# Row maxima of one head in four from differences of scores, keys in a ring of chunks, diagonal masks added on VectorE

## The chip, the cores and the metric

The kernel runs on one core of a Trainium2 chip. The metric is the device time of one execution in microseconds; lower is better. Engines are named as in the profile: PE (TensorE), VectorE (DVE), ScalarE (ACT), POOL (GpSimd) and SP (SyncE, which here only issues DMAs).

## What is computed

One transformer layer in float32 on 4096 tokens of width 256: layer norm, attention, residual, layer norm, mixture of experts, residual.

```python
x = x + attention(layernorm(x))     # 16 heads of width 16
x = x + moe(layernorm(x))           # 64 experts, 8 a token, and a shared one

attn = einsum('bhqd,bhkd->bhqk', q, k) * scale
bias = -slopes[:, None, None] * abs(d)          # d = key position - query position
bias = where(d < 0, -inf, bias)                 # a query sees its own and later keys
out  = softmax(attn + bias) @ v
```

The router takes the sigmoid of 64 logits, the best 4 of 8 groups and the best 8 experts of these; each expert takes at most 256 tokens.

## The kernel before

The program has four parts in time. **`project`** makes queries, keys and values of 8 blocks of 512 tokens and stores them in DRAM, queries and keys split in a high and a low part. **`attend_and_route`** does attention and, filled in between, the routing of the block before. **`experts`** and **`add_up`** follow.

*Units, chunks, steps, tiles.* A unit u is one block of 512 queries and one group of 4 heads, 32 units in all, four to a block. It sees `n_chunks(u) = 8 - u//4` chunks of 512 keys, chunk r=0 being the diagonal one. A chunk has four steps of 128 keys. In a step PE scores the 128 keys of four heads against 512 queries into two PSUM `pair` tiles (`score_pair`, L947, two heads each); ScalarE takes their exp into `probs` (L1111); PE multiplies the `probs` of the step before by `vals` into `mix` (L971). In the first four steps of a unit, those of its diagonal chunk, the pairs and the mix are 128 to 512 queries wide (L953 adds their masks), and 512 in all others.

*Maxima ahead.* The exps need each query's maximum over all of its keys, subtracted by rows of the matmul. So a unit's scores are computed a second time and earlier, with the queries on the partitions: a tile is 128 queries x 512 keys of one head, 16 tiles a chunk. PE scores it into one of three PSUM banks (`ring`, `RING = 3`, L918), and VectorE reduces it to a column of `maxima` (`max_tile`, L1248). Tile k waits for the maximum of tile k-3. The tiles of unit u+1, and the first of them four steps (`AHEAD`) before unit u+1 begins, are spread over the steps of unit u, four to a step or somewhat fewer where the number of chunks falls. In diagonal tiles two more matmuls with `masks` and `eye` (L923) put -1e30 on hidden keys, and a tile has 512, 384, 256 or 128 columns. The maxima of unit 0 are taken ahead of all steps (the **lead**), two heads at a time in `pair` (L918 and L923 with `pair`, VectorE L1475).

*The order.* Each engine's instructions are written out by hand. In a step PE has: tile 1, tile 2, fills, pair 0, tile 3, pair 1, tile 4, mix of the step before. Fills are single products of the router, turned mixes, and the rows of the maxima. VectorE has four maxima, and between them the router's ticks (`route`) for the block before. ScalarE has fills' copies, then two exps.

*Keys.* `keys` holds two units, each with 4096 key columns. A chunk is loaded by six DMAs on SP (`load_keys`, L820) when the chunk that lay in its place has been scored for the last time. Constant rows (positions and head markers) are loaded once for each of the two places (`load_key_rows`, L848). SP also issues values, queries, the maxima's rows (`keep_top`) and, at the start of a block, `load_x` of the block before (L844), which waits until that block's `base` is stored.

*POOL.* For each block it adds x to the projected attention (L1213, two instructions, each waits for `x_tile` and for ScalarE's copy L1142), then counts, base (L1229, L1232), and 32 indirect scatters of token rows to the experts' slots (L1237). The statistics of the second layer norm on VectorE (L1321) wait for the add. For the last block VectorE does the add (L1315), in the routing tail after all steps.

## Time and profile before

| | us |
|---|---|
| three runs | 2427.11, 2437.07, 2439.99 |
| median | 2437.07 |
| the profiled execution: time | 2438.54 |
| the profiled execution: span | 2436.8 |

Busy in that span: PE 2130.8 us (87%), VectorE 1666.9 (68%), ScalarE 1267.5 (52%), POOL 594.3 (24%). The mean granted clock of PE is 0.926 of full speed.

In time: `project` to about 120 us, the lead to 211, steps to about 2029, routing tail to 2118, experts and the sum after that. A row of the trace names the line of the kernel, the engine, what is written and what is read. "PEld" is PE loading weights. Where one row carries several instructions of a kind that follow each other, "x4" gives their number and the duration covers them all. In brackets stands the idle time of the engine before the row, and what ended it.

### The profile page before, as it was taken

The page shows a single profiled execution, that of the slowest core. Times are in us where ns is not written, and L with a number is a line of the kernel's source. Part 1 is how long each engine was busy: PE and PEld are TensorE (multiplying, and loading weights), DVE is VectorE, ACT ScalarE, POOL GpSimd, SP SyncE. Part 2 cuts the span into 40 slices and gives each one's busy share as a digit, 9 for nine tenths or more (in the row PEclk, how much of TensorE's full clock was granted, in tenths as well). Part 3 has the DMA queues.
Part 4 walks back from the last instruction along what each step waited for, and adds up shares of the span by engine and source line. Part 5 has one row for each costly group of instructions (what it writes and reads, how often), then busy time and mean ns, then how long its engine had stood idle before and what let it go on. Part 6 is the DMA issues. An engine that isn't in the chain of part 4 may idle for free. (4 is left out here: it accounts for less than half of the span.)

```text
span 2436.8 us, 37559 instructions
## 1 busy us (share of the span) xinstructions
PE 2130.8 (87%) x13854; PEld 1091.7 (45%) x13854; DVE 1666.9 (68%) x3388; ACT 1267.5 (52%) x1640; POOL 594.3 (24%) x579
## 2 busy tenths in 40 slices
PE   7858999999999999999999999999998885287880
PEld 4524344344444444444444444444444454266660
DVE  4578988887888888888788878777765645122221
ACT  2202766776666666666666666665564542032230
POOL 2400010112000032000400041024032236567772
PEclk9955999999999999999999998998998977699995
DMA  6872344445222242222322132222221206199987
GB/s 217 307 150 65 121 132 129 126 136 161 67 55 62 56 119 85 62 61 57 101 64 60 52 93 63 52 62 75 54 77 45 76 14 228 56 203 228 185 149 232
DMA packets 213820, 264.30 MB, mean 108 GB/s; under 512 B 37562, under 2 KB 138596, under 8 KB 213544
## 3 DMA queue, kind: packets, MB, share of 16 engines
q1 hardware_dynamic: 173672, 202.34, 29.3%
q0 software_dynamic: 38288, 54.87, 9.8%
q10 hardware_dynamic: 1680, 4.72, 0.5%
q8 instruction: 110, 1.80, 0.3%
q14 instruction: 70, 0.57, 0.1%
HBM read 174.98 MB, written 119.47 MB: 121 GB/s over the span
## 5 line engine op out<-in xcount | busy, mean ns | idle before, releaser
L1248 DVE TENSOR_REDUCE maxima<-ring 128x1 f32<-128x512 f32 (+3 forms) x2176 | 1279.2, 638 | 341.8 <-PE ring L918 178.3
L1111 ACT ACTIVATE probs<-pair 128x1024 f32<-128x1024 f32 (+3 forms) x1152 | 1043.6, 952 | 364.4 <-PE pair L947 286.1
L918 PE MATMUL ring<-keys,queries 50*128 50x512 f32 (+3 forms) x2176 | 775.2, 465 | 53.2 <-DVE maxima L1248 28.2
L918 PEld LDWEIGHTS ring<-keys,queries 50*128 50x128 f32 x2176 | 324.8, 189 | 661.4 <-DVE maxima L1248 511.6
L971 PE MATMUL mix<-probs,vals 128*32 128x512 f32 (+3 forms) x4608 | 586.0, 581 | 0.0
L947 PE MATMUL pair<-queries,keys 58*128 58x512 f32 (+3 forms) x2304 | 561.9, 429 | 18.0 <-ACT gate_up L1152 9.5
L947 PEld LDWEIGHTS pair<-queries,keys 58*128 58x128 f32 x2304 | 295.7, 191 | 106.4 <-issue 33.2
L1237 POOL DMA_INDIRECT slots<-rows,index x256 | 251.2, 981 | 156.7 <-DVE index L1451 79.9
L1223 POOL TENSOR_TENSOR total_in<-total,chosen 128x64 f32<-128x64 f32 x8 | 2.8, 353 | 972.4 <-DVE chosen L1414 972.4
L1641 POOL DMA_INDIRECT acc<-ye,slot_n x128 | 197.5, 1543 | 86.5 <-ACT ye L1599 54.7
L971 PEld LDWEIGHTS mix<-probs,vals 128*32 128x32 f32 x4608 | 91.4, 108 | 129.1 <-issue 106.7
L1561 PE MATMUL pair<-slot_t,weights 128*128 128x256 f32 x512 | 130.0, 400 | 0.0
L1614 DVE COPY slot_t<-pair 128x512 f32<-128x512 f32 x64 | 44.2, 691 | 119.6 <-PE pair L1549 119.6
L1196 POOL DMA_DIRECT2D slots<-empty x64 | 34.9, 545 | 358.9 <-PE pair L947 251.8
L1549 PE MATMUL pair<-ident,slot_n 128*128 128x128 f32 x256 | 42.6, 292 | 82.9 <-DMA slot_n<-slots 82.6
L923 PE MATMUL ring<-eye,masks 64*128 64x64 bf16 x992 | 109.0, 202 | 0.0
L1561 PEld LDWEIGHTS pair<-slot_t,weights 128*128 128x128 f32 x512 | 98.2, 202 | 12.4 <-issue 0.3
L1119 ACT COPY top_out<-pair 8x512 f32<-8x512 f32 x32 | 18.4, 575 | 163.5 <-PE pair L981 163.5
L1621 DVE TENSOR_TENSOR xhid<-pair,xsilu 128x256 f32<-128x256 f32 x64 | 27.2, 425 | 103.7 <-ACT xsilu L1591 103.7
L1599 ACT ACTIVATE ye<-ring,slot_n 128x256 f32<-128x256 f32 x128 | 53.7, 470 | 82.3 <-DMA acc<-ye,slot_n 71.2
L918 PE MATMUL pair<-keys,queries 50*128 50x512 f32 (+3 forms) x128 | 49.5, 769 | 43.7 <-DMA keys<-qk_parts 23.1
L1475 DVE TENSOR_REDUCE maxima<-pair 128x2 f32<-128x1024 f32 (+3 forms) x64 | 69.7, 1168 | 24.3 <-PE pair L923 24.0
(153 smaller groups left out, 1523.7 us busy)
## 6 DMA issues: line engine op xcount, KB each, us to landing
keys<-qk_parts SPq DMA_DIRECT2D x864, 64.0 KB, 2.4
vals<-v_padded SPq DMA_DIRECT2D x144, 256.0 KB, 2.9
weights<-in_experts SPq DMA_DIRECT2D x64, 384.0 KB, 6.7
slots<-empty POOLq DMA_DIRECT2D x64, 324.0 KB, 2.9
slot_n<-slots SPq DMA_DIRECT2D x64, 324.0 KB, 3.7
qk_parts<-parts SPq DMA_DIRECT2D x32, 512.0 KB, 2.9
queries<-qk_parts SPq DMA_DIRECT2D x192, 64.0 KB
v_padded<-vpad SPq DMA_DIRECT2D x8, 1024.0 KB, 5.0
```

The source lines that it names most:

```text
L918: last = nc.tensor.matmul(into[:, 0:QB - hidden], queries[rows, u % QUERIES_KEPT, l, n * P:(n + 1) * P], keys[rows, u % 2, l, key_slot(u, ...
L923: last = nc.tensor.matmul(into[:, c * HALF:(c + 1) * HALF], masks[half:half + HALF, c, :], eye[half:half + HALF, :], start=False, stop=Tru ...
L947: last = nc.tensor.matmul(into[:, a, 0:n], keys[rows, u % 2, l, first:first + P], queries[rows, u % QUERIES_KEPT, l, 0:n], start=True, sto ...
L971: last = nc.tensor.matmul(mix[VW * j:VW * (j + 1), 0:n], vals[:, at, k % TB, VW * j:VW * (j + 1)], probs[:, i % PROBS, j, 0:n], start=(i = ...
L1111: nc.scalar.activation(probs[:, i % PROBS, 2 * l:2 * l + 2, 0:n], pair_of(("scores", u, i, l))[:, :, 0:n], ACT.Exp).then_inc(pair_taken, 1)
L1237: nc.gpsimd.indirect_dma_start(slots_d, bass.IndirectOffsetOnAxis(ap=index8[:, n, k:k + 1], axis=0), rows[:, b % 2, n, :], None, bounds_ch ...
L1248: nc.vector.tensor_reduce(maxima[:, n, j:j + 1, r], tile_bank(v, t)[:, 0:QB - hidden], AX.X, ALU.max).then_inc(tiles_maxed, 1)
L1475: nc.vector.tensor_reduce(maxima[:, n, j:j + 2, r], pair[t // 2 % 2][:, :, 0:QB - hidden], AX.X, ALU.max).then_inc(tiles_maxed, 2)
L1561: last = nc.tensor.matmul(pair[e % 2][:, 1, k * CAP:(k + 1) * CAP], weights[:, e % W_KEPT, first:first + FE], slot_t[:, e % 2, c, :], star ...
L1599: nc.scalar.activation(ye[:, e % 4, s, :], ring[:, e % 2, s * D:(s + 1) * D], ACT.Copy, scale=slot_n[:, e % LOADS, s, W_COL + e:W_COL + e ...
L1614: nc.vector.tensor_copy(slot_t[:, e % 2].rearrange("p c s -> p (c s)"), pair[e % 2][:, 0, :]).then_inc(slot_copied, 1)
L1641: nc.gpsimd.indirect_dma_start(acc_d[a], bass.IndirectOffsetOnAxis(ap=slot_n[:, e % LOADS, s, ID_COL:ID_COL + 1].bitcast(I32), axis=0), ye ...
```

## The change

1. **Fused head.** In every chunk with r > 0 of units 1 to 31, one head of four (`fused_head`: 2 in even units, 3 in odd ones) has its maxima in another way. `project` also stores the differences between the first and the second 256 keys of each block, for that head (`diffs`, two parts). PE scores the tile in two matmuls of 256 columns, one with `diffs` (L977) and one with the second 256 keys (L978). ScalarE takes relu of the first into `risen` (L1179), 420 times in all. VectorE adds `risen` to the second and takes the maximum in one `tensor_tensor_reduce` (L1346): max(a, b) = relu(a - b) + b. The order of the heads in a chunk is such that this tile is the second of each step.
2. **Diagonal masks.** The tiles' mask matmuls (992 in the ring, 32 in the lead) go; VectorE adds a table `diagonal` and takes the maximum in one `tensor_tensor_reduce` (L1337). The lead's paired reductions of r = 0 become single ones. The masks of the pairs stay.
3. **Key ring.** `keys` is a ring of 11 chunks (`K_KEPT`). A chunk is loaded by eight DMAs (two for positions are new), and three more for `diffs` where r > 0; head markers are loaded once.
4. **x on POOL.** The loads of `x_tile` move from SP to POOL, behind the first 8 scatters of a block, and POOL's add moves between the second and the third 8 scatters of the block before. The weights' buffer has 34 places instead of 32.

```diff
+def fused_head(u):
+    return 2 + u % 2
+K_KEPT = 11
 # project, SP, VectorE and POOL
+                for n in range(2):
+                    wait_apart(sp, apart_low, 2 * b + n + 1, sp_paced)
+                    for odd in range(2):
+                        first = odd * HALF + (fused_head(odd) // 2 * 2 + fused_head(odd) % 2) * HD
+                        sp.dma_start(diffs_d[:, 2 * n + odd, :, bass.ts(b, HQ)].rearrange("s d t -> d s t"),
+                                     apart_parts[first:first + HD, n]).then_inc(apart_stored[n], 16)
+                        nc.vector.tensor_tensor(apart[:, n], whole[:, m, 0:HQ], whole[:, m, HQ:QB],
+                                                ALU.subtract).then_inc(apart_done, 1)
 # SP: load_keys
-                old = key_user_before(u, r)
-                if old:
-                    sp.wait_ge(pair_filled, scores_place(old[0], TB * (old[1] + 1) - 1))
+                if c >= K_KEPT:
+                    v, k = chunks[c - K_KEPT]
+                    sp.wait_ge(pair_filled, scores_place(v, TB * (k + 1) - 1))
...
+                    sp.dma_start(k_to[a * HALF + QK_ROWS:a * HALF + TOP_ROW, c % K_KEPT],
+                                 k_places[a, :, :, bass.ts(r, QB)]).then_inc(k_in[c % K_KEPT], 16)
+                if u and r:
+                    half = fused_head(u) % 2 * HALF
+                    for n, part in enumerate(K_PART):
+                        sp.dma_start(d_to[half + n * HD:half + (n + 1) * HD, c % K_KEPT],
+                                     diffs_d[part, hg, :, bass.ts(qb + r, HQ)]).then_inc(d_in[c % K_KEPT], 16)
 # PE: tile_scores
-                if r == 0:
-                    for c in range(2):
-                        last = nc.tensor.matmul(into[:, c * HALF:(c + 1) * HALF], masks[half:half + HALF, c, :],
-                                                eye[half:half + HALF, :], start=False, stop=True, skip_group_check=True)
+            def fused_scores(u, into, r, n, j):
+                rows, at = slice(j % 2 * HALF, j % 2 * HALF + TOP_ROW), (chunks_before[u] + r) % K_KEPT
+                lhs = queries[rows, u % QUERIES_KEPT, j // 2, n * P:(n + 1) * P]
+                nc.tensor.matmul(into[:, 0:HQ], lhs, diffs[rows, at, :], start=True, stop=True)
+                return nc.tensor.matmul(into[:, HQ:QB], lhs, keys[rows, at, j // 2, HQ:QB], start=True, stop=True,
+                                        skip_group_check=True)
 # ScalarE
+            def rise(v, t):
+                n = fused_place[v, t]
+                act.wait_ge(tile_filled, tile_place(v, t) + 1)
+                if n >= 2:
+                    act.wait_ge(tiles_maxed, n_tiles(0) + tile_place(*fused_tiles[n - 2]) + 1)
+                nc.scalar.activation(risen[:, n % 2], tile_bank(v, t)[:, 0:HQ], ACT.Relu).then_inc(risen_done, 1)
 # VectorE
+            def diagonal_max(n, j, scores):
+                width = QB - n * P
+                return nc.vector.tensor_tensor_reduce(scores, scores, diagonal[:, 0:width], 1.0, LOWEST,
+                                                      ALU.add, ALU.max, maxima[:, n, j:j + 1, 0])
...
+                if is_fused(v, t):
+                    count = fused_place[v, t]
+                    dve.wait_ge(risen_done, count + 1)
+                    lower = tile_bank(v, t)[:, HQ:QB]
+                    nc.vector.tensor_tensor_reduce(lower, risen[:, count % 2], lower, 1.0, LOWEST, ALU.add, ALU.max,
+                                                   maxima[:, n, j:j + 1, r]).then_inc(tiles_maxed, 1)
+                    return
 # POOL
+                scatter(b, 0)
+                if b < NB - 1:
+                    load_x(b + 1)
+                scatter(b, 1)
+                if b < NB - 2:
+                    add_x(b + 1)
+                scatter(b, 2)
+                scatter(b, 3)
```

*How the order moves.* PE, one step of a unit, before. `ring` is written by tiles, `pair` by the pairs, `mix` by the mix:

```order
L918 MATMUL ring<-keys,queries 128x512 x2
L947 MATMUL pair<-queries,keys 128x512 x2
L918 MATMUL ring<-keys,queries 128x512
L947 MATMUL pair<-queries,keys 128x512 x2
L918 MATMUL ring<-keys,queries 128x512
L971 MATMUL mix<-probs,vals 32x128 x4
```

The same step in the changed kernel:

```order
L970 MATMUL ring<-keys,queries 128x512
L977 MATMUL ring<-diffs,queries 128x256
L978 MATMUL ring<-keys,queries 128x256
L1006 MATMUL pair<-queries,keys 128x512 x2
L970 MATMUL ring<-keys,queries 128x512
L1006 MATMUL pair<-queries,keys 128x512 x2
L970 MATMUL ring<-keys,queries 128x512
L1030 MATMUL mix<-probs,vals 32x128 x4
```

The second tile of the step is now two matmuls; the places of all others are as they were.

VectorE in the changed kernel, the end of a diagonal chunk and two steps behind it:

```order
L1337 ISA ring,maxima<-ring,diagonal 128x512
L1337 ISA maxima 128x1
L1337 ISA ring,maxima<-ring,diagonal 128x128
L1337 ISA maxima 128x1
L1337 ISA ring,maxima<-ring,diagonal 128x384
L1337 ISA maxima 128x1
L1337 ISA ring,maxima<-ring,diagonal 128x256
L1337 ISA maxima 128x1
L1353 TENSOR_REDUCE maxima<-ring 128x1
L1346 ISA ring,maxima<-risen,ring 128x256
L1346 ISA maxima 128x1
L1353 TENSOR_REDUCE maxima<-ring 128x1 x3
```

Each `tensor_tensor_reduce` is two instructions, the second of which writes the 128x1 maxima; before, every one of these tiles was one `L1248 TENSOR_REDUCE`.

POOL around the end of one block's routing, before (`slots` is the scatters' target, `acc<-x_tile` the store of base):

```order
L1229 TENSOR_TENSOR x_tile<-x_tile,x 128x512 x2
L1232 DMA acc<-x_tile 128x4x256
L1237 DMA slots<-rows,index 16384x324 x32
L1213 TENSOR_TENSOR x<-x,x_tile 128x512 x2
L1223 TENSOR_TENSOR total_in<-total,chosen 128x64
```

And in the changed kernel:

```order
L1316 TENSOR_TENSOR x_tile<-x_tile,x 128x512 x2
L1319 DMA acc<-x_tile 128x4x256
L1296 DMA slots<-rows,index 16384x324 x8
L1284 DMA x_tile<-in_L_attn_x 128x4x256
L1296 DMA slots<-rows,index 16384x324 x8
L1291 TENSOR_TENSOR x<-x,x_tile 128x512 x2
L1296 DMA slots<-rows,index 16384x324 x16
L1310 TENSOR_TENSOR total_in<-total,chosen 128x64
```

The load and the add of the next block's x stand among the scatters. For the last block the add stays on VectorE, and the load stands behind the first 8 scatters of the block before.

## Rows read from the trace of the kernel before

**Rows 1.** Windows by stage: us; busy PE, PEld, DVE, ACT, POOL; granted clock, DMA, GB/s.
```profile
0.00:120.40 120.40, 96.74 (x334) 59.41 (x334) 57.30 (x152) 32.04 (x54) 44.90 (x41) 0.98 0.75 265
...
211.00:1925.00 1714.00, 1655.28 (x11521) 758.67 (x11520) 1381.99 (x2776) 1102.14 (x1300) 244.49 (x294) 0.97 0.29 82
```

**Rows 2.** Groups by form: count | busy us, mean ns | idle before, what ended it.
```profile
L1248 DVE TENSOR_REDUCE maxima<-ring 128x1 f32<-128x512 f32 x1804 | 1144.5, 684 | 267.3 <-PE ring L918 178.3 <-PE ring L923 84.2 <-issue 1.3
```

**Rows 3.** Timeline of a steady step: start us, duration us, instructions, [idle before <-releaser].
```profile
340.50 2.48 DVE L1248 TENSOR_REDUCE maxima<-ring 128x1 f32<-128x512 f32 x4 [0.22 <-PE ring L918]
...
340.75 1.94 ACT L1111 ACTIVATE probs<-pair 128x1024 f32<-128x1024 f32 x2 [0.77 <-PE pair L947]
341.25 0.18 PEld L918 LDWEIGHTS ring<-keys,queries 50*128 50x128 f32 x1 [0.52 <-DVE maxima L1248]
...
341.68 1.06 PE L971 MATMUL mix<-probs,vals 128*32 128x512 f32 x8
...
343.21 0.69 DVE L1248 TENSOR_REDUCE maxima<-ring 128x1 f32<-128x512 f32 x1 [0.22 <-PE ring L918]
```

**Rows 4.** Timeline of a diagonal step.
```profile
396.15 1.69 DVE L1248 TENSOR_REDUCE maxima<-ring 128x1 f32<-128x512 f32 x4 [1.07 <-PE ring L923]
...
396.89 0.38 PE L918 MATMUL ring<-keys,queries 50*128 50x256 f32 x1
...
397.28 1.07 PE L971 MATMUL mix<-probs,vals 128*32 128x512 f32 x8
...
398.89 0.69 DVE L1248 TENSOR_REDUCE maxima<-ring 128x1 f32<-128x512 f32 x1 [1.06 <-PE ring L923]
```

**Rows 5.** Timeline of VectorE: the first, the third and the last of 69 stretches.
```profile
220.52 5.11 DVE L1248 TENSOR_REDUCE maxima<-ring 128x1 f32<-128x512 f32 x8 [0.16 <-PE ring L918]
...
410.26 7.27 DVE L1248 TENSOR_REDUCE maxima<-ring 128x1 f32<-128x512 f32 x12 [0.18 <-PE ring L918]
...
1652.84 3.68 DVE L1248 TENSOR_REDUCE maxima<-ring 128x1 f32<-128x512 f32 x6 [0.18 <-PE ring L918]
```

**Rows 6.** Groups by form: prices, and two waits.
```profile
L1248 DVE TENSOR_REDUCE maxima<-ring 128x1 f32<-128x256 f32 x124 | 51.8, 418 | 12.7 <-PE ring L923 11.5
L1621 DVE TENSOR_TENSOR xhid<-pair,xsilu 128x256 f32<-128x256 f32 x64 | 27.2, 425 | 103.7 <-ACT xsilu L1591 103.7
L1315 DVE TENSOR_TENSOR x<-x,x_tile 128x512 f32<-128x512 f32 x2 | 1.4, 692 | 5.2 <-ACT x L1142 5.2
L1409 DVE MATCH_VALUE_LOAD struck<-top,allowed 128x8 f32 x32 | 2.6, 81 | 0.1
L1151 ACT ACTIVATE gate_tanh<-pair 128x256 f32<-128x256 f32 x32 | 12.3, 383 | 68.4 <-PE pair L996 61.0 <-DVE hid L1462 7.4
L1321 DVE BATCH_NORM_STATS2 stats<-x 128x6 f32<-128x256 f32 x32 | 11.8, 414 | 14.3 <-POOL x L1213 14.3
L1475 DVE TENSOR_REDUCE maxima<-pair 128x2 f32<-128x1024 f32 x58 | 65.9, 1218 | 23.4 <-PE pair L923 23.2 <-PE pair L918 0.2
```

**Rows 7.** Timeline, 1836 to 1848 us: ScalarE's copy of x, POOL's add, VectorE.
```profile
1836.28 0.59 ACT L1142 COPY x<-pair 128x512 f32<-128x512 f32 x1 [1.14 <-PE pair L996]
...
1845.61 2.50 POOL L1213 TENSOR_TENSOR x<-x,x_tile 128x512 f32<-128x512 f32 x2
1846.92 0.75 DVE L1321 BATCH_NORM_STATS2 stats<-x 128x6 f32<-128x256 f32 x2 [6.41 <-POOL x L1213]
```

**Rows 8.** Timeline of the start and of the tail; one row of DMA issues (KB, us to landing).
```profile
121.27 1.75 SPq L848 DMA_DIRECT2D keys<-k_rows  x2
...
137.29 0.80 PE L918 MATMUL pair<-keys,queries 50*128 50x512 f32 x2 [23.08 <-DMA keys<-qk_parts]
...
2026.48 1.00 POOL L1237 DMA_INDIRECT slots<-rows,index  x1 [0.30 <-issue]
...
2036.47 0.69 DVE L1315 TENSOR_TENSOR x<-x,x_tile 128x512 f32<-128x512 f32 x1 [4.23 <-ACT x L1142]
...
xin<-in_L_attn_x SPq DMA_DIRECT2D x8, 512.0 KB, 5.7
```

More of the change, by code:

```diff
@@ L53 @@
 HALF = P // 2
+HQ = QB // 2
 QK_ROWS = len(Q_PART) * HD
@@ L77 @@
 LOADS = 8
-W_KEPT = 32
+W_KEPT = 34
 W_ROW = 3 * D
@@ L764, in attend_and_route, with scored_tile_of, is_fused @@
     assert len({mixed_tile_of(t) for t in range(TB * HJ)}) == TB * HJ
+    def scored_tile_of(v, t):
+        r, n, j, hidden = mixed_tile_of(t)
+        if r:
+            j = ((1, 2, 3, 0), (0, 3, 2, 1))[v % 2][t % HJ]
+        return r, n, j, hidden
+    def is_fused(v, t):
+        r, n, j, hidden = scored_tile_of(v, t)
+        return r > 0 and j == fused_head(v)
+    fused_tiles = [(v, t) for v in range(1, UNITS) for t in range(n_tiles(v)) if is_fused(v, t)]
+    fused_place = {tile: n for n, tile in enumerate(fused_tiles)}
     def tile_place(v, t):
@@ L1160, in _ @@
                 for i in range(n_steps(u)):
+                    fused = [[tile for tile in part if is_fused(*tile)] for part in parts_at[u, i]]
+                    for tile in fused[0] + fused[1]:
+                        rise(*tile)
                     for extra in extras[u, i]:
@@ L1170, in _ @@
                     exps(u, i, 0)
+                    for tile in fused[2]:
+                        rise(*tile)
                     exps(u, i, 1)
+                    for tile in fused[3]:
+                        rise(*tile)
             take_mix(UNITS - 1)
```

213 lines of the change are left out of this document (125 added, 88 removed).

## The prediction

> **What bounds the kernel now.** The profiled execution took 2438.54 us (span 2436.8); the median of the three runs shown is 2437.07, 1.5 us less. I make the sum against 2438.5. I read busy time by stage first [rows 1]: of 1714 us in the main stage PE is busy 1655 and VectorE 1382, at a granted clock of 0.97, so PE is nearly full and VectorE is not idle enough to ignore. Busy shares don't say which of the two sets a step, so I next read what VectorE waits for ahead of the maxima of full tiles [rows 2]: 178.3 us for scores in the ring and 84.2 us for masks on diagonal scores. Then single steps in the timeline.
>
> A **steady step** [rows 3] is a loop through both engines. VectorE's maximum of the first tile starts at 340.50; the fourth tile's weights go into PE at 341.25, when that first maximum has freed its bank; the mix of the step before starts behind it at 341.68; behind that PE scores the first tile of the next step, whose maximum starts at 343.21. The pieces are 0.75 + 0.43 + 1.53 = 2.71 us. VectorE works 2.48 of these and idles 0.22; ScalarE idles 0.77. The second, third and fourth maxima are not on this loop.
>
> A **diagonal step** [rows 4] is the same loop with mask products on PE: maximum at 396.15, fourth tile at 396.89, mix at 397.28, next maximum at 398.89, that is 0.74 + 0.39 + 1.61 = 2.74. VectorE idles 1.06 of it, since half of its tiles are narrow.
>
> A **VectorE-bound step** is one in which the maxima run without a gap [rows 5]: at 410.26 twelve in 7.27 us, 0.606 each. Such stretches lie in the first steps of a unit, where mix and pair are narrow, and in steps that also carry routing work. In the timeline between 211 and 1925 us I counted 69 stretches of five or more, the first at 220.52 and the last at 1652.84, with 437 maxima together, so about 109 of the tiles that the change touches.
>
> **The change, part by part.** *Fused maxima in steady steps: 0.* The fused tile is always the second of its step. Its maximum gets shorter, but the loop runs through the first, so VectorE's idle time grows from 0.22 and nothing else moves. What covers the added relu is ScalarE's gap of 0.77 [rows 3] against 0.38 for one activation of 128x256 from PSUM [rows 6]; if that gap is gone it costs its 0.3 or so on each exp that follows. PE streams as many columns as before but loads weights once more for each fused tile, in the 0.52 that its loader idles before the fourth tile [rows 3]. Bounds: 0 to +20 (0.1 us, one more load of weights uncovered, on each of some 200 such steps).
>
> *Fused maxima where VectorE is the bound: -16.* Instead of one reduction of 512 columns (0.606 from start to start) there are two instructions, of 256 columns and a read of the accumulator, which the order shows. Nothing before has this pair. The nearest rows [rows 6]: a reduction of 256 columns takes 418 ns, an operation on two sources of 128x256, one in PSUM, 425; two reductions in a row overlap by 0.684 - 0.606 = 0.078, so the first part costs 0.425 - 0.078 = 0.35; the nearest to the read is the 128x8 load of 81 ns. Together 0.43, a saving of 0.18. On 109 tiles that is -19; I take -16, since a stretch that ends in a wait for PE gives some back. From below: -28 (no cost for the read, 0.26 each). From above: at a pair of 0.606 nothing, at one of 0.70 +10 (first rival).
>
> A rule speaks against this part. The Trainium skill, "ScalarE: Activation LUTs", section "Rules for kernel authors", says to give relu, max and add to VectorE and not to ScalarE. With the relu on VectorE the fused tile would cost, as an estimate, 0.43 + 0.35 = 0.78 and this term would be some +19 instead of -16; but the trace shows ScalarE with the idle time and VectorE as the bound in these stretches, so here the row decides against the rule.
>
> *Diagonal masks off PE: -6.* In the loop of [rows 4] mask products stand in two places. Between the fourth tile, of 256 columns, and the mix lie 0.39; the steady step has 0.43 there for 512 columns and no masks, and 256 columns fewer are 0.11 less, so 0.32 is left. Between the mix and the next maximum lie 1.61, in the steady step 1.53. On VectorE the first maximum becomes the operation with the table, and a read: 692 ns for two sources of 512 columns against 684 [rows 2, 6] is the same within 0.01, and the read is 0.08. New loop: 0.745 + 0.09 + 0.32 + 1.53 = 2.685, against 0.745 + 0.39 + 1.61 = 2.745, that is -0.06. A wait of about 1.06 for masks before the full tile marks the steps in which this loop holds: 84.2 / 1.06 = 80 of the 124 diagonal steps [rows 2, 4]. 80 x -0.06 = -5, and the narrow tiles' masks give one more. Bounds: without the read -0.15 a step, -12; at half rate (first rival) +38.
>
> *Routing on POOL: -10.* VectorE's statistics wait 14.3 us in all for POOL's add of x [rows 6]. At 1845.61 [rows 7] the add starts only behind the 32nd scatter, and VectorE waits 6.41 us, with the maxima queued behind it. Now the add comes behind 16 scatters, that is 16 x 1.30 = 21 us sooner by the scatters of [rows 8]; what is late next is ScalarE's copy of x, done at 1836.87, 8.7 us before the add [rows 7]. The other 16 scatters then wait for that copy, and their reader is far off. Bounds -14 to 0; I take -10, since a step that waits for VectorE elsewhere gives some back.
>
> *The last block's x: +5.* Its load leaves SP for POOL and stands there behind eight scatters, the first at 2026.48, each 1.00 and 0.30 to the next [rows 8]: it is issued at 2036.9 or so. A load of this size takes 5.7 us to land [rows 8], so x is there at 2042.6, where VectorE's add now starts at 2036.47 [rows 8]: 6 us late. Behind it is the chain of the last block's routing, which ends in POOL's last scatters; I take 5. Bounds 0 (the scatters of the block before hold POOL long enough) to +9.
>
> *Start: -1.* Ahead of queries and keys SP issues two loads of key rows in 1.75 us; PE then waits 23.08 for keys [rows 8]. These loads go, and a chunk needs two small ones more: -4, as their issue and the share of the DMA engines that 640 KB take come off the wait. The lead is bound by VectorE, whose paired reductions wait 23.4 us in all and then run 65.9 [rows 6]: eight of them (1218 ns for two tiles) become sixteen single ones of up to 0.69, each with a read, +3. Bounds -6 to +4.
>
> *Projections: +0.5.* Two subtractions and two masks more a block on VectorE, two on POOL, four stores: there VectorE is busy 57 of 120 us and POOL 45, and PE 97 covers them [rows 1]. Only the last block's stores end later. Bounds 0 to +4.
>
> *Keys in a ring: 0.* A chunk's slot comes free when its last pair is scored, four steps before the tiles that need it, some 10.8 us by [rows 3]. A chunk has up to twelve loads on SP; at 0.88 each, as two loads take in [rows 8], these are 10.5 us. If it isn't enough, PE would wait for keys; I put that into the range's upper end.
>
> Sum: 0 - 16 - 6 - 10 + 5 - 1 + 0.5 + 0 = -27.5. **2411 us**, 1.1% less; from the runs' median it would be 2409.5.
>
> **The rivals.** *The two-part instruction is dear: slower.* It reads two streams, writes one back into the bank it reads, and is followed by a read. The columns of a reduction cost (684 - 418) / 256 = 1.04 ns each [rows 2, 6]; at twice that, a 512-column one takes 0.53 more and a diagonal step 2.685 + 0.53 = 3.215, +0.47 on 80 steps, +38; the fused pair 0.43 + 0.27 = 0.70, +0.09 on 109 tiles, +10; the lead +8. With the other terms (-10 + 5 - 1 + 0.5) this gives +50.5, 2489. It decides against the change from a fused pair above 0.606 us and a diagonal surcharge above 0.15. For it: no row shows such a write into PSUM. Against it: the 425 ns row with one source in PSUM shows no such halving. The Trainium skill, "Vector Engine (DVE) Microarchitecture Reference", section "Points that are easy to get wrong", states that an instruction of this shape halves its rate when both sources are wider than bf16 and in SBUF; here one is in PSUM. Chance 0.10.
>
> *The relu is on the path: slower.* Where ScalarE has no gap, in the 129 steps that also carry a product of the router (98) or a turned mix (31) by the program's tables, each fused tile's relu (0.38) holds up an exp, and with it a mix: +49, which gives 2438.5 + 49 - 27.5 = 2460. It decides where ScalarE idles under 0.38 in a step; [rows 3] speaks against it. Chance 0.05.
>
> *No change.* The stretches without a gap turn out bound by PE as soon as VectorE is faster, and the routing's chain is late elsewhere: -2 of the fused term, -3 of the diagonal one and -3 of POOL's, with +5, leave 2435.5. For it: PE is busy 1655 of 1714 us [rows 1]. Chance 0.17.
>
> *The loop opens: much faster.* If the loop of [rows 3] can slide so that VectorE's shorter maxima count in steady steps too, these fall to what VectorE and PE need, some 2.46: -0.24 on some 195 steps, 2411 - 47 = 2364. Against it: the fused tile never is the first. Chance 0.06.
>
> **How the numbers follow.** The forecast has the rest, 0.62, with its own range 2397 to 2426 from the bounds of its terms. The range 2388 to 2446 leaves out the dear instruction, the open loop and most of the second rival. A measurement can tell 0.5%, 12 us. Faster by more (under 2425): nearly all of the forecast, the open loop and a little of no change, 0.66. Slower by more (over 2449): the dear instruction and a part of the relu rival, 0.14. The rest is 0.20.
>
> **What would show it.** The steady step still 2.70, VectorE's idle time in it 0.45; the fused pair at 0.43; stretches of twelve tiles 0.5 us shorter; the diagonal step 2.68; no wait of the statistics on POOL in mid-run; the last block's add some 6 us later. The forecast is wrong if PE waits for keys, if the second part of the instruction takes 0.2 or more, or if the steady step moves.

## The result, and the profile after

The changed kernel takes 2371.68 us (median of four runs, 2368.54 to 2381.22) where the kernel before takes 2433.48 (four, 2427.11 to 2439.99): a ratio of 0.9752, 95% interval 0.9711 to 0.9794, some 60 us less. The forecast of 2411 had the sign; its size was less than half of that, and the time lies below the range (2388 to 2446). The profiled execution took 2368.54 (span 2366.7), 70.0 less than the one of before.

To see where the 70 us came from I took the start of each of the 576 steps' mixes in both traces and compared steps one by one. Up to the first mix: -4.8. Between first and last mix: -67.4. From there to the last scatters of the routing: +5.3, and -3.2 in the experts. So nearly all is in the steps. By the times from one mix to the next they fall into parts:

| steps | us |
|---|---|
| 16 steps, each over 1 us shorter now, that before ran wholly or in part at a granted clock of 0.50 | -47.1 |
| 123 others in which PE scored diagonal tiles before | -15.3 |
| others of units 3, 7, 11, 15 and 19, ahead of a smaller block | +10.6 |
| others among the first four steps of a unit | -6.7 |
| the rest | -8.8 |

The largest part is one that the prediction has no term for. In eleven of the 16 steps the low clock follows waits of PE of 0.98 to 8.15 us. The other five, in units 6, 10 and 17, became 6.6 us shorter together and have no such wait ahead. Four of the 16 are in units 20 and 27: three of unit 20 took 10.13, 4.35 and 3.96 us before and take 3.73, 2.65 and 2.65 now, one of unit 27 took 12.09 and takes 2.65. The trace of before shows how such a step comes about. The first fence has the windows around unit 20's (columns as in [rows 1]), the second the timeline of three engines in it.

```profile
1668.00:1672.00 4.00, 3.72 (x30) 1.81 (x26) 3.79 (x9) 2.74 (x3) 2.92 (x3) 1.00 0.06 15
1672.00:1676.00 4.00, 1.87 (x14) 0.66 (x14) 0.05 (x1) 1.13 (x2) 3.26 (x4) 1.00 0.33 97
1676.00:1680.00 4.00, 1.76 (x9) 1.23 (x10) 3.00 (x8) 0.00 (x0) 2.15 (x2) 0.52 0.32 68
1680.00:1684.00 4.00, 4.00 (x22) 1.54 (x19) 0.98 (x2) 2.62 (x3) 0.00 (x0) 0.50 0.12 16
1684.00:1688.00 4.00, 4.00 (x28) 2.28 (x24) 2.04 (x8) 2.05 (x2) 0.00 (x0) 0.50 0.02 4
1688.00:1692.00 4.00, 4.00 (x30) 2.17 (x28) 2.29 (x9) 1.90 (x2) 0.00 (x0) 0.77 0.00 0
1692.00:1696.00 4.00, 4.00 (x40) 1.95 (x38) 3.73 (x9) 3.34 (x6) 0.00 (x0) 1.00 0.08 23
```

```profile
1675.65 2.50 POOL L1213 TENSOR_TENSOR x<-x,x_tile 128x512 f32<-128x512 f32 x2
1676.97 0.75 DVE L1321 BATCH_NORM_STATS2 stats<-x 128x6 f32<-128x256 f32 x2 [4.92 <-POOL x L1213]
...
1678.24 0.47 PE L918 MATMUL ring<-keys,queries 50*128 50x128 f32 x1 [4.37 <-DVE maxima L1248]
```

POOL's add comes late, VectorE waits 4.92 for it with the maxima behind, PE waits 4.37 for the maxima. Then the granted clock falls from 1.00 to 0.50 (the chip's lower level, 1.2 GHz) and stays there until about 1690, with PE "4.00 of 4.00 busy" all the while. These three steps take 18.44 us, and 9.03 in the changed kernel: 9.4 for a wait of PE of 4.37, of which 0.3 belongs to the masks (b1 below, which has the masks on PE, gives 9.1). The busy column hides the rest.

Unit 27's 12.09 has another cause, and here are its rows, from the timeline of before, PE and SP's queue:

```profile
1941.19 2.84 SPq L820 DMA_DIRECT2D keys<-qk_parts  x6
...
1947.01 0.76 PE L918 MATMUL ring<-keys,queries 50*128 50x512 f32 x2 [8.15 <-issue]
```

PE idles 8.15 us until it scores unit 30's first tiles. The page puts this down to "issue"; what arrives just then are the keys of that unit, which SP issued only at 1941.19, behind queries whose load waits for an older unit's scores. In the changed kernel the ring lets SP issue keys far ahead, the last of them at 1786.7, before PE needs any of unit 30's.

Counted over windows of 4 us between first and last mix, from 224 and from 220 us on, 37 of 451 lie below a granted clock of 0.9 before, 14 of 434 after. The groups by form after, for [rows 2, 6]:

```profile
L1353 DVE TENSOR_REDUCE maxima<-ring 128x1 f32<-128x512 f32 x1260 | 830.7, 686 | 212.4 <-PE ring L978 128.4 <-PE ring L970 79.7
L1346 DVE CUSTOM_DVE_ANT_0 ring<-risen,ring 128x256 f32<-128x256 f32 x420 | 176.6, 420 | 48.5 <-ACT risen L1179 48.3
L1346 DVE DVE_READ_ACCUMULATOR2_ANT maxima<- 128x1 f32 x420 | 59.2, 141 | 0.0
L1337 DVE CUSTOM_DVE_ANT_0 ring<-ring,diagonal 128x512 f32<-128x512 f32 x124 | 86.8, 700 | 52.0 <-PE ring L970 50.8 <-issue 0.5
L1337 DVE DVE_READ_ACCUMULATOR2_ANT maxima<- 128x1 f32 x512 | 72.3, 141 | 0.0
L1179 ACT ACTIVATE risen<-ring 128x256 f32<-128x256 f32 x420 | 161.4, 384 | 214.4 <-PE ring L978 204.1 <-PE ring L970 7.0 <-DVE maxima L1353 3.0
L1426 DVE BATCH_NORM_STATS2 stats<-x 128x6 f32<-128x256 f32 x32 | 11.8, 414 | 0.0
```

The statistics (L1426) no longer wait for POOL at all. VectorE's idle time before the fused operation, 48.5 us, is nearly all a wait for the relu. A steady step after, beside [rows 3]:

```profile
337.45 0.69 DVE L1353 TENSOR_REDUCE maxima<-ring 128x1 f32<-128x512 f32 x1 [0.47 <-PE ring L978]
337.50 0.38 ACT L1179 ACTIVATE risen<-ring 128x256 f32<-128x256 f32 x1 [0.49 <-PE ring L978]
337.78 1.94 ACT L1170 ACTIVATE probs<-pair 128x1024 f32<-128x1024 f32 x2
338.06 0.42 DVE L1346 CUSTOM_DVE_ANT_0 ring<-risen,ring 128x256 f32<-128x256 f32 x1
...
340.16 0.69 DVE L1353 TENSOR_REDUCE maxima<-ring 128x1 f32<-128x512 f32 x1 [0.48 <-PE ring L978]
...
408.93 0.42 DVE L1346 CUSTOM_DVE_ANT_0 ring<-risen,ring 128x256 f32<-128x256 f32 x1
409.26 0.14 DVE L1346 DVE_READ_ACCUMULATOR2_ANT maxima<- 128x1 f32 x1
409.26 1.28 DVE L1353 TENSOR_REDUCE maxima<-ring 128x1 f32<-128x512 f32 x2
```

The loop from first maximum to first maximum is 2.71 as before, and VectorE idles 0.47 in it, up from 0.22. The last three rows are from a stretch in which VectorE never waits: the fused pair takes 0.33 from its start to that of the next reduction, which begins together with the read of 141 ns.

### The profile page after: what moved, and what is told of

The parts are those of the page before. It is cut to its first block and busy times, and to the rows that moved or that the text cites. A ratio compares the mean times of both kernels' runs of the same rounds, so it can differ in the third digit from the quotient of the medians.

```text
span 2366.7 us, 38906 instructions
## 1 busy us (share of the span) xinstructions
PE 2061.0 (87%) x13250; PEld 1059.5 (45%) x13250; DVE 1619.3 (68%) x4360; ACT 1385.4 (59%) x2060; POOL 615.9 (26%) x603
## 5 line engine op out<-in xcount | busy, mean ns | idle before, releaser
L1353 DVE TENSOR_REDUCE maxima<-ring 128x1 f32<-128x512 f32 x1260 | 830.7, 686 | 212.4 <-PE ring L978 128.4
L970 PE MATMUL ring<-keys,queries 50*128 50x512 f32 x1756 | 722.3, 451 | 46.1 <-DVE maxima L1337 20.4
L1030 PE MATMUL mix<-probs,vals 128*32 128x512 f32 (+3 forms) x4608 | 578.3, 574 | 0.1
L970 PEld LDWEIGHTS ring<-keys,queries 50*128 50x128 f32 x1756 | 297.9, 187 | 613.2 <-DVE maxima L1353 310.6
L1006 PE MATMUL pair<-queries,keys 58*128 58x512 f32 (+3 forms) x2304 | 529.8, 414 | 22.6 <-ACT gate_up L1219 9.9
L1337 DVE CUSTOM_DVE_ANT_0 ring<-ring,diagonal 128x512 f32<-128x512 f32 x496 | 234.1, 514 | 104.9 <-PE ring L970 101.6
L1179 ACT ACTIVATE risen<-ring 128x256 f32<-128x256 f32 x420 | 161.4, 384 | 214.4 <-PE ring L978 204.1
L1346 DVE CUSTOM_DVE_ANT_0 ring<-risen,ring 128x256 f32<-128x256 f32 x420 | 176.6, 420 | 48.5 <-ACT risen L1179 48.3
L977 PE MATMUL ring<-diffs,queries 50*128 50x256 f32 x420 | 160.1, 381 | 0.6 <-DVE maxima L1353 0.6
L978 PE MATMUL ring<-keys,queries 50*128 50x256 f32 x420 | 117.6, 280 | 0.0
```

The costliest lines, as they stand in the source:

```text
L970: return nc.tensor.matmul(into[:, 0:QB - hidden], queries[rows, u % QUERIES_KEPT, l, n * P:(n + 1) * P], keys[rows, (chunks_before[u] + r) ...
L977: nc.tensor.matmul(into[:, 0:HQ], lhs, diffs[rows, at, :], start=True, stop=True)
L1006: last = nc.tensor.matmul(into[:, a, 0:n], keys[rows, at, l, k % TB * P:(k % TB + 1) * P], queries[rows, u % QUERIES_KEPT, l, 0:n], start= ...
L1030: last = nc.tensor.matmul(mix[VW * j:VW * (j + 1), 0:n], vals[:, at, k % TB, VW * j:VW * (j + 1)], probs[:, i % PROBS, j, 0:n], start=(i = ...
L1179: nc.scalar.activation(risen[:, n % 2], tile_bank(v, t)[:, 0:HQ], ACT.Relu).then_inc(risen_done, 1)
L1337: return nc.vector.tensor_tensor_reduce(scores, scores, diagonal[:, 0:width], 1.0, LOWEST, ALU.add, ALU.max, maxima[:, n, j:j + 1, 0])
```

## The experiments

The theory after reading the two traces: the gain is that of waits removed (POOL's add, keys), each with the low clock behind it; fused heads and masks give the rest. The rivals: the maxima give most of it, or one of the two waits alone does. Differences in us below are of ratios, on a time before of about 2435. The interval of the changed kernel is some 10 us to either side, so effects under that are read from steps of the traces.

**x1, no fused head** (all of a head's scores by plain reductions, no loads of differences):

```diff
-        return r > 0 and j == fused_head(v)
+        return False
...
-                if u and r:
+                if False:
```

> The changed kernel with no fused head: every tile is one reduction again, and the differences are not loaded. Theory (the fused pair saves about 0.25 us where VectorE is the bound, and costs about 0.1 a step in the units whose tiles don't come four to a step): steps of units 0, 1 and 2 back to 2.39 instead of 2.15 in the third and fourth step, steady steps 2.70, units 3, 7, 11 and 15 shorter by some 9 us together, all in all 10 to 20 us slower than the changed kernel, some 2387. Rival (the fused pair is what brings the whole surplus over the forecast, by shortening the loop of all steps): 40 us or more slower, some 2412.

Measured: 2384.75, ratio 0.978 (0.9761 to 0.98), 7 us above the changed kernel, which the intervals alone don't separate. The steps show where it lies: the third and fourth of units 1 and 2, bound by VectorE, go back from 2.27 and 2.15 to 2.40 and 2.38; the steady step is 2.70 either way; but in unit 3 steps of 3.41 and 2.92 fall to 2.71. Over all steps that ran at full clock in both traces, x1 is 8.1 us shorter in units 3, 7, 11, 15 and 19 and 17.7 longer elsewhere. So the fused heads gain in one place and lose in another, and at most a small part of the 60 us is theirs.

**x5, fused only where the tile is the second of its step:**

```diff
+    seconds = {parts[1][0] for parts in parts_at.values() if parts[1]}
...
-        return r > 0 and j == fused_head(v)
+        return r > 0 and j == fused_head(v) and (v, t) in seconds
```

> The changed kernel with a tile fused only where it is the second of its step (in the units before a smaller block the tiles come three and a half to a step, and the fused one stands at every place in turn; elsewhere nothing changes). Theory (a fused tile at the third or fourth place has its relu behind an exp on ScalarE, and the first tile of the next step waits for it): steps of 3.41 and 2.92 in unit 3 back to 2.71, units 3, 7, 11 and 15 some 4.3, 1, 4 and 1 us shorter, 8 to 12 us faster than the changed kernel, a ratio to the kernel before of 0.971. Rival (these units are longer because their keys come late): no change.

Measured: 2361.95 (2359.69 to 2364.98), ratio 0.9688 (0.9663 to 0.9713): 16 us faster than the changed kernel, with intervals that just touch, and 22 faster than without fused heads, which is clear of them. By the steps at full clock in both traces it is 9.2 us faster than the changed kernel, 8.7 of them in units 3, 7, 11, 15 and 19. What it takes away is seen in unit 3 of the changed kernel, where a step scores three or four tiles and the fused one moves through the step (timeline of ScalarE, VectorE and PE's weights):

```profile
499.23 1.94 ACT L1170 ACTIVATE probs<-pair 128x1024 f32<-128x1024 f32 x2 [0.48 <-PE pair L1006]
...
501.05 0.39 ACT L1179 ACTIVATE risen<-ring 128x256 f32<-128x256 f32 x1
...
501.47 0.43 DVE L1346 CUSTOM_DVE_ANT_0 ring<-risen,ring 128x256 f32<-128x256 f32 x1 [1.20 <-ACT risen L1179]
...
502.01 0.18 PEld L970 LDWEIGHTS ring<-keys,queries 50*128 50x128 f32 x1 [1.15 <-DVE maxima L1346]
```

The relu stands behind two exps on ScalarE, VectorE idles 1.20 for it, and PE's loader 1.15 for the bank; that step takes 3.41 where its like takes 2.71 in this experiment. The Trainium skill, "ScalarE: Activation LUTs", section "Rules for kernel authors", gives relu to VectorE. No run here puts it there, so the rule was not put to the test. What the 22 us between x1 and x5 show is that fused heads with the relu on ScalarE beat plain reductions where ScalarE has the gap.

**x2, masks back on PE** (mask products behind diagonal scores, plain reductions):

```diff
+                if r == 0:
+                    for c in range(2):
+                        last = nc.tensor.matmul(into[:, c * HALF:(c + 1) * HALF], masks[half:half + HALF, c, :], ...)
...
-                if r == 0:
-                    diagonal_max(n, j, tile_bank(v, t)[:, 0:QB - hidden]).then_inc(tiles_maxed, 1)
-                    return
```

> The changed kernel with the masks of diagonal tiles as matmuls on PE and plain reductions on VectorE, the lead's in pairs again. Theory (a diagonal step gains 0.09 from the masks' way, and 0.15 in the step with the rows of maxima): diagonal steps 2.74 instead of 2.65, 10 us slower than the changed kernel, some 2382. Rival (the masks are behind the missing 35 us): 30 us or more slower, some 2402.

Measured: 2387.55, ratio 0.9797 (0.9776 to 0.9818), 11 us above the changed kernel at the edge of what the intervals separate. In the steps it is plain: the diagonal steps go from 2.65 back to 2.74, those with more work from 3.73 to 3.88. At full clock in both traces that is 12.4 us in 119 steps with diagonal tiles, and nothing (-0.1) in all others.

**x3, POOL's add behind all 32 scatters again:**

```diff
-            add_x(0)
...
+                if b < NB - 1:
+                    add_x(b)
...
-                if b < NB - 2:
-                    add_x(b + 1)
```

> The changed kernel with POOL's add of x behind all 32 scatters of the block before, the load of x as changed. Theory (a wait for POOL lets PE idle 4 to 6 us, after which PE runs at a granted clock of 0.50 for some 12 us more, so that each wait costs twice its length or more): the three waits of 14.3 us in all come back, and with the lower clock behind them cost 25 us, some 2396; in units 20 and 24 three or four steps of 4 us and more behind the long one, at a granted clock of 0.50. Rival (the sum as forecast, a wait costs its own length at most): 10 us, some 2382.

Measured: 2415.36, ratio 0.9905 (0.9886 to 0.9925): 37 us above the changed kernel, more than either side gave. The waits of VectorE and its timeline:

```profile
DVE stats L1425 <- POOL x L1291: 36.0, 5, 16.3
...
1652.89 2.50 POOL L1291 TENSOR_TENSOR x<-x,x_tile 128x512 f32<-128x512 f32 x2
1654.20 0.75 DVE L1425 BATCH_NORM_STATS2 stats<-x 128x6 f32<-128x256 f32 x2 [6.53 <-POOL x L1291]
1655.53 0.47 PE L970 MATMUL ring<-keys,queries 50*128 50x128 f32 x1 [6.25 <-DVE maxima L1336]
```

The same order on POOL waits 36.0 us here and 14.3 before [rows 6]: the scatters take as long as they did (32 of 1.30), while the steps in between have become shorter, so VectorE comes to the add sooner. Unit 20's steps go from 3.73, 2.65, 2.65 to 11.67, 4.01, 3.92. The longest wait, 16.3, lies in unit 29, behind the place in unit 27 where the wait for keys is gone: that step takes 20.92, 3.40 in the changed kernel and 7.46 before.

**x4, keys issued late** (a chunk is loaded only when the unit two before reaches the same chunk, the ring as it is; in late units the rows of the maxima also go behind the keys again, as they did before):

```diff
+            loaded = [K_KEPT]
...
+                    while loaded[0] < len(chunks) and loaded[0] <= c + K_KEPT and chunks[loaded[0]] <= (u + 2, r):
+                        load_keys(*chunks[loaded[0]])
+                        loaded[0] += 1
...
-                    if c + K_KEPT < len(chunks):
-                        load_keys(*chunks[c + K_KEPT])
...
```

> The changed kernel with keys loaded no earlier than before: a chunk of unit u+2 is asked for only at the same chunk of unit u, although the ring has room for eleven. Theory (in the late units with two chunks the keys of unit 30 came only at the moment when they were needed; PE idled 8.15 us for them, which the profile put down to issue, and then ran at a granted clock of 0.50): the step of 12.09 in unit 27 comes back, with some 4 us more behind it, 12 to 20 us slower than the changed kernel, some 2387. Rival (the 8.15 us belonged to the load of x in SP's queue, which has moved to POOL): within 5 us, some 2373.

Measured: 2397.83, ratio 0.9843 (0.982 to 0.9865), 22 us above the changed kernel. The wait of unit 27 is back, 2.65 to 13.06, in the form it had before:

```profile
1895.64 1.42 SPq L878 DMA_DIRECT2D keys<-qk_parts  x3
...
1903.66 0.76 PE L975 MATMUL ring<-keys,queries 50*128 50x512 f32 x2 [9.71 <-issue]
```

That settles what "issue" stood for: only the order of SP's queue was put back, and the idle came with it, ahead of products whose keys were issued from 1895.64 on. The rival, the load of x, is out too: it is on POOL here.

**b1, the kernel before with POOL's order alone** (the loads of x on POOL, half of the scatters behind the add):

```diff
-                for n in range(TB):
-                    for k in range(TOPK):
...
+                scatter(b, 0)
+                if b < NB - 1:
+                    load_x(b + 1)
+                scatter(b, 1)
+                if b < NB - 2:
+                    add_x(b + 1)
+                scatter(b, 2)
+                scatter(b, 3)
```

> The kernel before with one part of the change alone: POOL loads x behind 8 scatters and adds it behind 16. Theory (a wait also costs the lower clock behind it): unit 20's three steps of 10.13, 4.35 and 3.96 become some 2.7 each, unit 24's 9.09 too, 20 us faster than the kernel before in all, a ratio of 0.992; the wait of 8.15 for keys in unit 27 stays. Rival (as forecast, waits cost their length less what is given back, and the tail 5): 5 us, 0.998.

Measured: 2418.84, ratio 0.9919 (0.9891 to 0.9948), 20 us less than before. Unit 20's steps go from 10.13, 4.35, 3.96 to 3.88, 2.74, 2.73; the one of 12.09 in unit 27 stays, at 12.30. Its windows:

```profile
1916.00:1920.00 4.00, 3.03 (x28) 1.37 (x24) 2.21 (x7) 2.28 (x3) 2.92 (x3) 1.00 0.20 49
1920.00:1924.00 4.00, 0.00 (x0) 0.00 (x0) 0.00 (x0) 0.00 (x0) 3.25 (x4) 0.64 0.50 123
1924.00:1928.00 4.00, 0.61 (x6) 0.64 (x7) 0.00 (x0) 0.00 (x0) 3.09 (x4) 0.50 0.62 188
1928.00:1932.00 4.00, 4.00 (x30) 1.96 (x28) 1.87 (x4) 2.05 (x2) 3.09 (x4) 0.50 0.02 0
```

PE, VectorE and ScalarE stand still for the keys from 1920 to 1924, and then PE works at 0.50. That the load of x has left SP's queue changes nothing in this wait.

**x8, the ring of keys alone** (the changed kernel with x1's, x2's and x3's edits together; the loads of x stay on POOL, and so does the longer tail, here by 4.8 us):

> The changed kernel without its other parts: no fused head, masks on PE, POOL's add behind all 32 scatters; what is left of the change is the ring of keys (and x loaded by POOL). Theory (the ring takes away PE's wait for keys in unit 27 and the late keys of units 17 and 24, with the lower clock behind them): the step of 12.09 gone, 12 to 20 us faster than the kernel before, a ratio of 0.994. Rival (earlier keys only bring the units to the wait for POOL sooner): the stages shift, the waits of the statistics for POOL grow from 14.3 us, no gain, 1.000.

Measured: 2443.24, ratio 1.0015 (0.9998 to 1.0031): alone, the ring gives nothing. Unit 27's step does fall from 12.09 to 2.73, but a step of unit 24 grows from 9.09 to 14.73 and one of unit 29 from 7.46 to 20.18, and the statistics wait 33.3 us for POOL instead of 14.3. The time that keys no longer take is spent waiting for POOL: between first and last mix the trace is 4.3 us longer than before.

**x15, ring and POOL's order together** (x1's and x2's edits):

> The changed kernel without fused heads and with the masks on PE: the ring of keys and POOL's order of x are left, each of which alone gave 0 and 20 us. Theory (the two take away waits that stand behind each other, so that only together they give all; the maxima's two edits add 7 and 11 as measured by taking them away): a ratio to the kernel before of 0.9825, 43 us. Rival (the parts add up as each alone: 20 us, and the edits of the maxima give 40 together when both are there): 0.992.

Measured: 2398.02, ratio 0.9856 (0.9834 to 0.9878), 35 us less than before. So 20 and 0 alone are 35 together; each of the three also has the longer tail. The two waits stand one behind the other on the way to the same routing work, and a ring that takes one away pays only where the other goes as well.

**x13, what a wait of PE costs** (the changed kernel with three idle reductions on VectorE in step 14 of unit 1, eight in that of unit 2):

```diff
+                        if part == 3 and i == 14 and u in (1, 2):
+                            for k in range((0, 3, 8)[u]):
+                                nc.vector.tensor_reduce(idle_max[:, k:k + 1], diagonal[:], AX.X, ALU.max)
```

> The changed kernel with two idle stretches put into steady steps: in step 14 VectorE does 3 reductions more of 512 columns (1.8 us) in unit 1 and 8 more (4.8 us) in unit 2, of a table, into a tile that nobody reads. VectorE's spare 0.48 a step comes off. Theory (a long idle of PE is followed by a stretch at a granted clock of 0.50): unit 2's step grows by 4.3 and the three or four behind it by about 1.5 each, 8 to 10 us in all; unit 1's grows by 1.3 and nothing behind it. Rival (a wait costs its length): 4.3 and 1.3.

It ran once (2378.28 us), so only its steps are read. The short wait: its step goes from 2.70 to 3.92, the next is unchanged, 1.2 in all. The long wait: 2.71 to 7.18, and the next step 2.70 to 3.99, though VectorE has nothing more to do there; 4.5 and 1.3 on top. Windows around it:

```profile
432.00:436.00 4.00, 3.87 (x25) 1.40 (x26) 3.53 (x9) 3.52 (x6) 0.54 (x1) 1.00 0.60 165
436.00:440.00 4.00, 1.84 (x16) 0.72 (x8) 4.00 (x8) 2.93 (x4) 0.54 (x1) 0.96 0.27 97
440.00:444.00 4.00, 1.91 (x9) 0.48 (x9) 3.61 (x8) 0.00 (x0) 0.00 (x0) 0.50 0.39 100
444.00:446.00 2.00, 2.00 (x11) 1.23 (x8) 0.50 (x1) 0.45 (x2) 0.00 (x0) 0.50 0.01 3
446.00:448.00 2.00, 2.00 (x14) 0.67 (x14) 1.73 (x5) 1.88 (x2) 0.00 (x0) 0.86 0.00 0
448.00:452.00 4.00, 3.85 (x26) 1.77 (x24) 3.19 (x9) 3.14 (x5) 0.54 (x1) 1.00 0.43 149
```

And PE's two waits, from its timeline:

```profile
350.72 0.50 PE L971 MATMUL ring<-keys,queries 50*128 50x512 f32 x1 [1.30 <-DVE maxima L1354]
...
442.09 0.79 PE L971 MATMUL ring<-keys,queries 50*128 50x512 f32 x1 [4.25 <-DVE maxima L1354]
```

After the wait of 1.30 the granted clock stays at 1.00. After the one of 4.25 it is 0.50, and back at 1.00 after 448. That a wait of PE can bring on the low clock is shown, by one run in which nothing else was changed; its size, 5.8 us for a wait of 4.25, is below the 8 to 10 expected and the 9 for one of 4.37 in unit 20 of before. The length of the wait alone does not decide it: in the kernel before, PE waits 0.98 and 1.31 ahead of 1975.42 and 1977.30, and the granted clock is 0.57 from 1976 to 1980 and 0.50 from 1980 to 1984.

**x6, the mix ahead of the fourth tile on PE**, **x11, the mix in two halves of its columns** (the second between the first two tiles of the next step), **x12, x11 with x5's edit and an earlier load of the last x**, and **x9, x6 with those two**: tries to cut the loop of the steady step.

```diff
+                    if half_mixed:
+                        mix_step(*half_mixed.pop(), halves=(1,))
...
-                        mix_step(u, i - 1)
...
+                        mix_step(*step, halves=(0,))
+                        half_mixed.append(step)
```

> The changed kernel with the mix of the step before put ahead of the fourth tile on PE instead of behind it. Theory (the steady step of 2.70 is the loop first maximum, fourth tile, mix, next first tile; the mix needs nothing of that maximum): the loop is cut, steady steps fall to what PE needs, some 2.45, in about 200 steps, 40 to 50 us faster than the changed kernel, a ratio of 0.957. Rival (PE is full in a steady step, its busy time of 97% is the bound): steady steps stay at 2.70, within 5 us.

> The changed kernel with the mix split by its columns: the first half stays behind the fourth tile, the second half goes between the first and the second tile of the next step. Theory (a step is 0.75 of a maximum, and then what stands on PE between the tile that waits for it and the next tile; moving the whole mix ahead of the fourth tile only moved it behind the third, with a pair: 0.75 + 0.66 + 1.00 + 0.53 = 2.94, as was measured; half a mix between two tiles leaves 2.2 for the loop): steady steps fall to PE's own 2.45 to 2.5, in about 200 steps, 40 us faster than the changed kernel, a ratio of 0.959. Rival (the fused tile, now later, makes ScalarE's relu and two exps the bound, 2.3 and a wait): steps of 2.6 or more, under 20 us, 0.969.

> The changed kernel with the split mix, fused tiles only at the second place, and the last block's x loaded ahead of the 32 scatters of the block before. Theory: the split mix 40 us, the second place 12 as measured, and POOL's wait of 5.36 for the last index gone, 5 us: 57 us faster than the changed kernel, a ratio of 0.952. Rival as beside it, without the split's gain: 0.966.

> The changed kernel with the two edits of the runs beside it (fused only at the second place; mix ahead of the fourth tile), and the last block's load of x on POOL ahead of the 32 scatters of the block before instead of behind 8. Theory: the gains add up, and the wait of POOL's last scatters for the index, 5.36 us, goes: 55 to 65 us faster than the changed kernel, a ratio of 0.950. Rival: only the smaller two count, 13 to 17 us faster, 0.969.

Measured: x6 2477.0, ratio 1.0156 (1.0122 to 1.0191); x11 2506.16, 1.0256 (1.0226 to 1.0287); x12 2489.07, 1.0204 (1.0184 to 1.0224); x9 2472.69, 1.0125 (1.0087 to 1.0163). The theory that the loop alone holds the steady step fell. In x6 the wait only moves to the third tile (PE idles 0.32 ahead of it), and the step is 2.94. In x12 the loop is cut, which shows in diagonal steps, 2.65 to 2.45; but the steady step stays (timeline of PE, a step from half mix to half mix):

```profile
443.53 0.64 PE L1033 MATMUL mix<-probs,vals 128*32 128x256 f32 x8
444.10 0.50 PE L972 MATMUL ring<-keys,queries 50*128 50x512 f32 x1
444.53 0.64 PE L1033 MATMUL mix<-probs,vals 128*32 128x256 f32 x8
445.10 0.38 PE L979 MATMUL ring<-diffs,queries 50*128 50x256 f32 x1
...
446.24 0.64 PE L1033 MATMUL mix<-probs,vals 128*32 128x256 f32 x8
```

From 443.53 to 446.24 PE goes from one product to the next, 2.71 in all. A tile of scores by itself between two half mixes takes 0.43 there, from 444.10 to 444.53, when the next mix starts. In the steady step of before two of them take 0.50 together, and the next product starts 0.34 after the first of them:

```profile
342.67 0.50 PE L918 MATMUL ring<-keys,queries 50*128 50x512 f32 x2
343.01 0.63 PE L947 MATMUL pair<-queries,keys 58*128 58x512 f32 x3
```

So splitting the mix also separates tiles that ran side by side, and in the steady step that loses what the loop gave. That step is held by PE's work as much as by the loop. The 120 us and more that x12 loses to x5 lie in other steps: from first to last step its trace is 148 us longer, 52 of these in steps with a granted clock below 0.9 in either trace, and the rest in many steps that grow by 0.3 to 0.6 each, such as the last two of a unit (2.70 to 3.01) and steps with more work (3.72 to 4.12, 4.76 to 5.33). Why these grew no run took apart.

**x16, x5 with the last block's x loaded ahead of the 32 scatters:**

```diff
+                if b == NB - 2:
+                    load_x(b + 1)
```

> The changed kernel with tiles fused only at the second place of a step, and the last block's x loaded ahead of the 32 scatters of the block before. Theory: the 12 to 15 us of the first edit as measured, and 5 of the 12.0 us that VectorE waits for x in the tail, with POOL's wait of 5.36 for the last index: a ratio of 0.9665. Rival (the tail's end is set by the weights or the scatters): as the first edit alone, 0.9688.

Measured: 2359.76 (2358.96 to 2362.8), ratio 0.9695 (0.9678 to 0.9712), the same as x5. The last 32 scatters start 45.2 us after the last mix instead of 46.4 in x5, since VectorE now waits 5.0 for the scatters that the load has pushed back.

## Why the prediction came out too high

**Right.** The steady step stayed at 2.70, with VectorE's idle time at 0.47 (0.45 forecast). The two-part instruction is not dear: 420 ns at 256 columns and 700 at 512, in the bank that it reads, beside 425 and 692 in the rows it was priced by. The rule of the Trainium skill, "Vector Engine (DVE) Microarchitecture Reference", section "Points that are easy to get wrong", was not put to the test, since none of the two-part operations here has both sources in SBUF. The statistics stopped waiting for POOL. The tail's +5 is there (+5.3 in the trace) and for the reason given: the last block's add waits for the load of x, and starts 15.3 us after the last mix instead of 7.5:

```profile
1972.07 1.29 DVE L1420 TENSOR_TENSOR x<-x,x_tile 128x512 f32<-128x512 f32 x2 [12.04 <-DMA x_tile<-in_L_attn_x]
```

**Sizes that were off.** The fused pair was put at 0.43 and takes 0.33, since the read runs beside the instructions next to it. "-6" for the masks is 11 by x2 and 12.4 by its steps, at 2.65 a step where 2.685 was forecast. The start gave 4.8 instead of 1, with the projections' +0.5 somewhere in it. The lead's +3 did not come: with the lead's masks back on PE (x2) the first mix starts at 220.9, against 220.0 in the changed kernel and up to 221.5 in runs with the same start (x3). The loads' -4 did: x8 and x15, which keep the ring and have the masks on PE, start it at 220.8 and 220.6, and the kernel before at 224.8.

**A wrong premise.** "The fused tile is always the second of its step" does not hold in units 3, 7, 11, 15 and 19: ahead of a smaller block a step takes three to three and a half tiles. The relu then is on the path, as in the second rival, but in other steps than that rival named. It cost some 8 to 9 us by the steps of x1 and x5 (16 by x5's median). The term that was forecast at -16 came to -7 by x1's median; elsewhere fused heads gave 17.7 by steps. That this is close to 16 is in part luck: the pair saves 0.606 - 0.33 = 0.28 instead of 0.18, which on the 109 tiles that were counted would be 30.

**The steps that failed** are "Routing on POOL: -10" and "Keys in a ring: 0". With the start, the tail and the projections, which x15 holds too, they were forecast at -10 + 0 - 1 + 5 + 0.5 = -5.5; x15 gave -35. Three readings were missing:

- The wait for keys was in the trace of before, 8.15 us of PE, under "issue". The prediction asked only whether the ring could make PE wait, and never whether PE was waiting for keys already.
- A wait of PE was priced by its length, or less. The clock behind it comes on top: 9 us in all for a wait of 4.37 in unit 20. [Rows 1] had the sign of it: a granted clock of 0.97 over 1714 us is some 3%, about 50 us of full speed, and "PE is nearly full, 1655 of 1714" was taken as work where part of it was work at half speed. The same stage has 0.99 after.
- The two waits were summed as if apart. Taking POOL's away from the kernel before gives 20 (b1), the ring's 0 (x8), both 35; putting one back into the changed kernel costs 37 (x3) or 22 (x4). The bound of -14 to 0 on POOL's term came from the 14.3 us of waiting in one trace, and x3 has 36.0 for the same order of scatters.

**What stays open.** 35 by x15, 7 by x1 and 11 by x2 make 53 of 60; the rest is within the intervals. The experts' -3.2 is no effect that these runs show: from the last scatters to the end, kernels with the same experts took 321.7 (x5) to 327.6 us (x16). The low clock is not always behind a wait: before, a stretch from 1502 to 1516 us runs at 0.51 with PE busy all the time, and PE busy 3.87 of 4.00 us just ahead of it; two short ones at 754.6 and 1065.2 are like it. The stretch at 1502 is gone in b1, which has one at 1555.9 instead, with PE busy just ahead of it too. So the 6.6 us of units 6, 10 and 17 can't be put down to a wait that was removed. Why these stretches fell was not found, nor why the wait made in x13 cost less than that of unit 20.

## What to carry to other kernels

Ask of a stage's granted clock below 1.00 which windows it comes from, before calling the engine full: behind a wait of PE there can be a stretch at half speed that the busy time counts as work. Idle time put down to "issue" ahead of a product is worth one look at the DMA queue, for operands that were issued late. And two waits on the way to the same work are priced together, with each removed alone and with both, since the second takes up what the first gives back.

## What the runs showed of the hardware

The read of the accumulator has a record of 141 ns, but in a row of instructions it is hidden: the fused pair of 256 columns takes 0.33 from start to start. A custom operation that reads PSUM and SBUF and writes back into the bank that it reads costs 325 ns at 128 columns, 451 at 256, 580 at 384 and 700 at 512, close to a plain reduction's 684. Of waits of PE, one of 1.30 us left its granted clock at 1.00 and one of 4.25 was followed by 0.50 (x13); but in the kernel before 0.50 also followed two waits of 0.98 and 1.31, and it came at 1502 us with no such wait ahead.
